# Expert scores by DMA to all partitions instead of by products, four up banks, downs three units behind

## The chip, the cores and the metric

The kernel runs on one core of a Trainium2 chip. The metric is the device time of one execution in microseconds. The engines are PE (matrix products, with PEld for its weight loads), DVE (elementwise work and reductions), ACT (activations and copies), POOL (general elementwise work) and SP (here it only issues DMAs). They run side by side and are ordered by semaphores.

## The reference

Two layers, each a cross attention followed by a mixture of experts, over x and a context of shape (128, 64, 128), which are 8192 tokens of width 128. Nothing of the first layer is touched. The part that the change touches is the last feed-forward block: eight experts with two chosen per token, hidden width 176, and a shared expert of the same width.

```python
scores = jax.nn.sigmoid((xf @ gate_w.T).astype(jnp.float32))
biased = scores + expert_bias
_, sel = jax.lax.top_k(biased, TOP_K)
top_scores = jnp.take_along_axis(scores, sel, axis=-1)
...
routed_in = (xf[token_ids] * scores_sorted[:, None]).astype(x.dtype)
h = _masked_grouped_mm(routed_in.astype(jnp.bfloat16), w_up.astype(jnp.bfloat16), onehot)
h = jnp.square(jax.nn.relu(h.astype(jnp.bfloat16)))
routed_out = _masked_grouped_mm(h.astype(jnp.bfloat16), w_down.astype(jnp.bfloat16), onehot)
hs = jnp.square(jax.nn.relu(xf @ shared_w_up.T))
shared_out = hs @ shared_w_down.T
out = combined.reshape(-1, TOP_K, dim).sum(axis=1) + shared_out
```

## The kernel before, in words

The kernel runs in stages with a barrier of all engines between them. The change is in the last two.

**The attention stage of the second layer** works in slots (`for s in range(N_SLOTS)`, 27 of them). Each slot advances 16 chunks of 512 tokens, each chunk in a different step of its work. The engines' programs are written out by hand: the order within a slot is the order of the calls. At its end a chunk's rows are normalised, turned by PE in the shared bank `turn_one`, stored in DRAM (`xeT_d`, L1430), and multiplied with the expert gate (`expert_gates`, L2010). ACT takes the exponential of the gate values into `sc` (`expert_exp`, L1700). Every fourth slot DVE does `routing(q)` (L1898 to L1919) for four chunks: the sigmoid, the two largest scores, a mask on all eight. The last four operations (L1916 to L1919) split the masked scores into three bf16 parts, `partsR`, which together hold the f32 value. `turn_one` is used in the order of the list `FILLS`; each fill waits until ACT has emptied the bank of the one before.

**The expert loop** goes through the 16 chunks c of 512 tokens. Expert hidden widths of 176 are packed: a pair of experts fills three units of 128 rows, 12 units (KE) for the eight experts, and the middle unit of three is two half products of one expert each. With two units of the shared expert (KS, f32) there are 14 steps `at` per chunk (KA), in the order `ORDER`: the shared ones are steps 6 and 10. One step is:

- PE: the up product of unit `at` into a PSUM bank (L2277, the halves L2274, the shared one L2270), from `xsc`, the chunk's rows scaled by the expert's scores, or from the unscaled rows `xeb`
- ACT: relu (L2172, shared L2175)
- DVE: the square (L2206, shared L2208)
- PE: the down product into the chunk's sum bank, four pieces of 128 tokens (L2245, shared L2248, eight pieces since f32 goes in two), done for unit `at - 2` behind the up of `at`

There are two up banks, two relu buffers and three square buffers. After step 2 DVE adds the residual to the sum of the chunk before (`output`, L2194), and SP stores it (L2144).

The scores have to lie along the free axis, the same on all 128 partitions, to scale the turned rows. For that, POOL copies the chunk's parts (L2154), PE transposes them after step 1 (L2224), ACT copies the result to `scT` (L2164), and at steps 4 to 11 PE multiplies it with a 0/1 matrix `pick` (L2231), which sums the three parts of one expert and spreads them over all partitions of a PSUM bank. DVE multiplies that bank with the rows into `xsc` for the next chunk (`scaled`, L2188). The scaling of chunk 0 stands ahead of the loop (`prologue`). SP loads the rows (`load_rows`, L2137) three chunks ahead.

## Time and profile before

| | us |
|---|---|
| median of 3 runs | 1692.35 (1689.44 to 1694.69) |
| the profiled execution | 1690.59 |
| its span, first to last instruction | 1688.8 |
| mean TensorE clock granted | 0.919 |
| busy over the span: PE / DVE / ACT / POOL | 1496.8 / 939.2 / 764.2 / 644.6 |
| expert loop, from its first load to the end | 1451.84 to 1688.8 |

The shares over the span are averages over stages that have nothing in common. What the change touches is the last seventh of the time, which needs its own reading: a table by stretches, and then the timeline of a single chunk.

### The profile page before, as it was taken

The numbers are of one execution on the slowest core, as the hardware profiler recorded it, in microseconds if no ns is written. First come the engines' busy times: TensorE is split into PE (matmuls) and PEld (weight loads), VectorE is DVE, ScalarE is ACT, GpSimd is POOL, SyncE is SP. The second block draws the span as 40 slices with busy tenths as digits, with TensorE's granted clock in tenths as the row PEclk, the third lists the DMA queues.
The fourth block names the chain that finished last, engine by engine and source line by source line (L and its number), as shares of the span: only waits on it lengthen the run. The fifth ranks groups of instructions, "written<-read, shape, count | busy, mean of one in ns | idle before, by whom it ended". The sixth has DMA issues, their size and how long they took to land. (4 is left out here: it accounts for less than half of the span.)

```text
span 1688.8 us, 32201 instructions
## 1 busy us (share of the span) xinstructions
PE 1496.8 (89%) x12045; PEld 990.7 (59%) x12106; DVE 939.2 (56%) x2548; ACT 764.2 (45%) x2003; POOL 644.6 (38%) x798
## 2 busy tenths in 40 slices
PE   5989999999978999979999958799988786699998
PEld 3545555555545666659888835566666665355554
DVE  5677777777664422223333324456556466588886
ACT  4756766676643222212222214444453433366665
POOL 2144344344331577734444443336444547000000
PEclk9999999999988999989999979998887665699999
DMA  4200111010006101022222122333332230011111
GB/s 143 86 27 20 33 34 31 20 33 14 14 1 237 35 29 36 29 59 69 82 65 85 42 73 94 107 104 108 115 95 91 71 100 20 32 38 39 38 38 32
DMA packets 115163, 102.15 MB, mean 60 GB/s; under 512 B 21640, under 2 KB 89908, under 8 KB 115008
## 3 DMA queue, kind: packets, MB, share of 16 engines
q1 hardware_dynamic: 108352, 89.49, 17.4%
q0 software_dynamic: 6656, 10.61, 2.0%
q8 instruction: 96, 1.57, 0.4%
q14 instruction: 59, 0.48, 0.1%
HBM read 58.18 MB, written 45.04 MB: 61 GB/s over the span
## 5 line engine op out<-in xcount | busy, mean ns | idle before, releaser
L741 PE MATMUL quad<-whhT,hT 128*128 128x384 f32 x384 | 154.8, 527 | 0.0
L891 POOL DMA_INDIRECT dispatched<-x2R,scatterR x128 | 125.0, 977 | 42.7 <-issue 41.0
L2172 ACT ACTIVATE relu<-quad 128x512 bf16<-128x512 f32 x192 | 110.9, 593 | 65.5 <-PE quad L2277 33.0
L1134 POOL DMA_INDIRECT choice_out<-eout,home x80 | 80.6, 1008 | 130.1 <-DVE eout L1176 117.9
L1001 DVE TENSOR_TENSOR hidden<-quad,silu 128x512 f32<-128x512 f32 x80 | 55.3, 692 | 134.6 <-ACT silu L905 134.1
L1185 DVE TENSOR_TENSOR ehid<-quad,esilu 128x512 f32<-128x512 f32 x80 | 55.3, 692 | 126.3 <-ACT esilu L1158 126.3
L1556 POOL TENSOR_TENSOR fac<-ms,minus_half 128x32 f32<-128x32 f32 x16 | 87.3, 5458 | 91.7 <-DVE ms L1857 91.7
L905 ACT ACTIVATE silu<-quad 128x512 f32<-128x512 f32 x80 | 47.8, 598 | 162.0 <-PE quad L1044 162.0
L1158 ACT ACTIVATE esilu<-quad 128x512 f32<-128x512 f32 x80 | 47.8, 597 | 161.3 <-PE quad L1210 161.3
L294 POOL TENSOR_SCALAR rs<-sq_sum 128x4 f32<-128x4 f32 x48 | 12.6, 262 | 251.3 <-ACT squares L389 251.3
L1033 PEld LDWEIGHTS pair_s<-shared_w,hidden 128*128 128x128 f32 x640 | 83.9, 191 | 38.6 <-issue 35.5
L2206 DVE TENSOR_TENSOR hid<-relu 128x512 bf16<-128x512 bf16 x192 | 80.8, 421 | 34.4 <-ACT relu L2172 32.4
L741 PEld LDWEIGHTS quad<-whhT,hT 128*128 128x128 f32 x384 | 67.1, 194 | 39.1 <-issue 13.7
L2188 DVE TENSOR_TENSOR xsc<-quad,xeb 128x512 bf16<-128x512 f32 x128 | 87.1, 683 | 4.7 <-DMA xeb<-expert_rows_turned 4.4
L1043 PE MATMUL quad<-x2TR,shared_w 128*128 128x512 f32 x160 | 83.9, 606 | 4.1 <-DMA shared_w<-in_L_ffn_su_dram 4.1
L1758 DVE SCALAR_TENSOR_TENSOR hm<-th,quad 128x512 f32<-128x512 f32 x48 | 33.0, 687 | 96.1 <-ACT th L1620 96.1
L2057 PEld LDWEIGHTS bank_t<-vaug,x2R 64*64 64x64 f32 x2048 | 75.2, 157 | 17.1 <-issue 16.5
L1033 PE MATMUL pair_s<-shared_w,hidden 128*128 128x128 f32 x640 | 84.5, 275 | 0.5 <-DVE hidden L1001 0.5
L1961 PE MATMUL quad<-x2TR,shared_w 128*128 128x512 f32 x96 | 58.8, 699 | 28.2 <-DVE hm L1758 16.7
L1210 PE MATMUL quad<-xgT,rg 128*128 128x256 f32 x320 | 83.2, 383 | 0.5 <-issue 0.5
L2154 POOL COPY parts<-partsR 128x96 bf16<-128x96 bf16 x16 | 4.3, 268 | 206.6 <-PE bank_t L2224 189.5
L1044 PE MATMUL quad<-x2TR,shared_w 128*128 128x512 f32 x160 | 82.9, 600 | 0.0
(327 smaller groups left out, 3671.6 us busy)
## 6 DMA issues: line engine op xcount, KB each, us to landing
choice_out<-clear SPq DMA_DIRECT2D x16, 512.0 KB, 9.3
gb<-choice_out SPq DMA_DIRECT2D x16, 512.0 KB, 3.9
dispatched<-x2TR SPq DMA_DIRECT2D x13, 400.0 KB, 4.8
xg<-dispatched SPq DMA_DIRECT2D x40, 130.0 KB, 2.2
pin<-in_ctx_dram SPq DMA_DIRECT2D x64, 64.0 KB, 2.4
xin<-in_x_dram SPq DMA_DIRECT2D x16, 256.0 KB, 2.8
xres<-in_x_dram SPq DMA_DIRECT2D x16, 256.0 KB, 2.9
ct<-in_ctx_dram SPq DMA_DIRECT2D x16, 256.0 KB, 3.0
```

What stands on the lines that cost most here:

```text
L741: nc.tensor.matmul(gates[:, j, P:4 * P], turned[:, j * P:(j + 1) * P], whhT[:], start=False, stop=False, skip_group_check=True)
L891: nc.gpsimd.indirect_dma_start(out=dispatched, out_offset=bass.IndirectOffsetOnAxis(ap=scatterR[:, k, t:t + 1], axis=0), in_=x2R[:, t, :], ...
L1033: last = nc.tensor.matmul(down_bank[b][:, t * P:(t + 1) * P], hidden[j % 2][:, t * P:(t + 1) * P], sd[:, j, :], start=(j == 0 and t == 0), ...
L1043: nc.tensor.matmul(gate_bank[j % 2][:], sg[:, j * P:(j + 1) * P], xT, start=True, stop=True)
L1044: nc.tensor.matmul(up_bank[j % 2][:], su[:, j * P:(j + 1) * P], xT, start=True, stop=True).then_inc(s_gu, 1)
L1134: nc.gpsimd.indirect_dma_start(out=choice_out, out_offset=bass.IndirectOffsetOnAxis(ap=home[r % GROUPS][:, t:t + 1], axis=0), in_=eout[r % ...
L1210: last = nc.tensor.matmul(bank[u][:, a * GROUP:(a + 1) * GROUP], w[r // GROUPS][:, j * P:(j + 1) * P], xgT[r % 2][:], start=True, stop=True)
L1556: nc.gpsimd.tensor_tensor(fac[:].rearrange("p (j h) -> p j h", h=NH), ms[:].rearrange("p (j h) -> p j h", h=NH), minus_half[:, 0:NH].unsqu ...
L2057: last = nc.tensor.matmul(u_one[half(q), at:at + HD + 1], cmat[b][half(q), part, frm:frm + 64], vaug[b][half(q), 2 * part + j, h, :], star ...
L2172: nc.scalar.activation(relu[k % 2][:], hid_bank[at % 2][:], ACT.Relu).then_inc(E_["relu"], 1)
L2188: nc.vector.tensor_tensor(xsc[b][:, e, :], spread_bank[e % 2][:], xeb[c % 3][:], ALU.mult).then_inc(E_["scaled"], 1)
L2206: nc.vector.tensor_tensor(hid[k % 3][:], relu[k % 2][:], relu[k % 2][:], ALU.mult).then_inc(E_["sq"], 1)
```

## The change

The three bf16 parts, `partsR`, `pick`, the transposes, the ACT copy and the spread products are gone. The masked scores stay f32 in one of two buffers `sc`. One slot after routing, PE turns the 128x128 block of four chunks in `turn_one`, ACT copies it to `score_rows`, and SP stores it in DRAM by chunk and expert with four DMAs. The attention stage gets one slot more (28). In the expert loop SP loads, for each chunk, two halves of four experts: 2048 f32 values (8 KB) from DRAM, the same for all 128 partitions (1 MB written). There are two buffers of each half. DVE scales from them. The spread banks serve as up banks, four in all, with three relu and four square buffers, and the down product is that of `at - 3`. The first up product of a unit waits only for the experts it needs. The residual is added after step 3.

```diff
+        scores_d = nc.dram_tensor("scores_by_expert", [CHUNKS, NE, CT, P], F32).ap()
+        d_scst = lasting_sem("scores_stored")
-        N_SLOTS = CHUNKS + GATED
+        N_SLOTS = ROUTED + 2 + CHUNKS - RC
+            FILLS += [("scores", group(s, ROUTED + 1, RC))] if group(s, ROUTED + 1, RC) >= 0 else []
+                def store_scores(q):
+                    sp.wait_ge(s_empty, filled("scores", q))
+                    for k in range(RC):
+                        rows = score_rows[CT * NE * k:CT * NE * (k + 1)]
+                        sp.dma_start(scores_d[RC * q + k].rearrange("e t n -> t e n"), rows).then_inc(d_scst, 16)
...
                 def expert_constants():
...
-                    nc.gpsimd.memset(pick[:], 0.0).then_inc(s_pick, 1)
-                    for part in range(3):
-                        pool.wait_ge(s_pick, part + 1)
-                        nc.gpsimd.affine_select(out=pick[:], in_=pick[:], compare_op=ALU.not_equal, fill=1.0, base=-NE * part,
...
                 def expert_exp(c):
+                    q = c // RC
                     act.wait_ge(s_fill, filled("egates", c))
-                    wait(act, s_parts, c // RC)
+                    if q >= 2:
+                        act.wait_ge(s_fill, filled("scores", q - 2))
...
+                def scores_out(q):
+                    act.wait_ge(s_fill, filled("scores", q))
+                    wait(act, d_scst, 16 * RC * q)
+                    nc.scalar.activation(score_rows[:], turn_one[:, 0:P], ACT.Identity).then_inc(s_empty, 1)
...
-                    done(nc.vector.tensor_tensor(sc[:], sc[:], ehit[:], ALU.mult))
-                    rows = partsR[:, RT * q:RT * q + RT, :]
-                    done(nc.vector.tensor_copy(rows[:, :, 0:NE], sc[:]))
-                    done(nc.vector.tensor_tensor(sc[:], sc[:], rows[:, :, 0:NE], ALU.subtract))
-                    done(nc.vector.tensor_copy(rows[:, :, NE:2 * NE], sc[:]))
-                    nc.vector.tensor_tensor(rows[:, :, 2 * NE:], sc[:], rows[:, :, NE:2 * NE], ALU.subtract).then_inc(s_parts, 1)
+                    nc.vector.tensor_tensor(scores[:], scores[:], ehit[:], ALU.mult).then_inc(s_scored, 1)
...
+                def turn_scores(q):
+                    pe.wait_ge(s_scored, q + 1)
+                    pe.wait_ge(s_empty, FILL["scores", q])
+                    nc.tensor.transpose(turn_one[:, 0:P], sc[q % 2][:].rearrange("p t e -> p (t e)"), identity[:]).then_inc(s_fill, 1)
...
+        scb = [[sb(f"scb{b}{h}", [P, HALF, CT, P]) for h in range(2)] for b in range(2)]
+        LAG, BANKS = 3, 4
-        relu = [sb(f"relu{k}", [P, W], BF16) for k in range(2)]; hid = [sb(f"hid{k}", [P, W], BF16) for k in range(3)]
+        relu = [sb(f"relu{k}", [P, W], BF16) for k in range(LAG)]; hid = [sb(f"hid{k}", [P, W], BF16) for k in range(LAG + 1)]
-        hid_bank, sum_bank = [bank_xn, bank_z], bank_s
+        hid_bank, sum_bank = [bank_r, bank_hn, bank_xn, bank_z], bank_s
-        OUT = 2
+        OUT = 3
...
+                def load_scores(c, h):
+                    if c >= 2:
+                        sp.wait_ge(E_["scaled"], NE * (c - 2) + HALF * h + HALF)
+                    sp.wait_ge(d_scst, 16 * RC * (c // RC) + 16 * RC)
+                    source = scores_d[c, HALF * h:HALF * h + HALF].rearrange("e t n -> (e t n)")
+                    sp.dma_start(scb[c % 2][h][:].rearrange("p e t n -> p (e t n)"),
+                                 source.rearrange("(o n) -> o n", o=1).to_broadcast([P, HALF * W])).then_inc(e_scores[c % 2][h], 16)
+                load_scores(0, 0)
+                load_rows(0)
+                load_scores(0, 1)
+                load_rows(1)
+                for h in range(2):
+                    load_scores(1, h)
+                load_rows(2)
                 for i in range(0, PAIRS):
                     for b in range(2):
+                        if 2 * i + b + 2 < CHUNKS:
+                            for h in range(2):
+                                load_scores(2 * i + b + 2, h)
                         sp.wait_ge(E_["out"], 2 * i + b + 1)
...
-                            wait(act, E_["sq"], KE * c + k - 1)
-                            nc.scalar.activation(relu[k % 2][:], hid_bank[at % 2][:], ACT.Relu).then_inc(E_["relu"], 1)
+                            wait(act, E_["sq"], KE * c + k + 1 - LAG)
+                            nc.scalar.activation(relu[k % LAG][:], hid_bank[(KA * c + at) % BANKS][:], ACT.Relu).then_inc(E_["relu"], 1)
...
-                    v.wait_ge(E_["spread"], NE * c + e + 1)
-                    nc.vector.tensor_tensor(xsc[b][:, e, :], spread_bank[e % 2][:], xeb[c % 3][:],
+                    if e % HALF == 0:
+                        v.wait_ge(e_scores[b][e // HALF], 16 * (c // 2) + 16)
+                    nc.vector.tensor_tensor(xsc[b][:, e, :], scb[b][e // HALF][:, e % HALF].rearrange("p t n -> p (t n)"), xeb[c % 3][:],
...
-                        wait(pe, E_["relu"], KA * c + at - 1)
+                        wait(pe, E_["relu"], KA * c + at + 1 - BANKS)
-                            pe.wait_ge(E_["scaled"], NE * c + NE)
+                        if k < KE:
+                            pe.wait_ge(E_["scaled"], NE * c + 2 * (k // 3) + 1 + (k % 3 > 0))
...
-                        if more and at == PARTS:
-                            scores_turned(c + 1)
-                        if more and SPREAD <= at < SPREAD + NE:
-                            spread(c + 1, at - SPREAD)
-                        if at >= 2:
-                            down(c, b, at - 2)
+                        if at >= LAG:
+                            down(c, b, at - LAG)
```

## Rows read from the trace of the kernel before

**Rows 1.** Busy time by stretch: PE, PEld, DVE, ACT, POOL, clock, DMA share, GB/s.
```profile
1554.10:1568.40 14.30, 13.84 (x99) 7.43 (x100) 11.62 (x25) 8.48 (x15) 0.27 (x1) 1.00 0.13 38
```

**Rows 2.** Timeline, PE, one chunk: start us, duration us, operation, [idle before it].
```profile
1552.74 0.41 PE L2274 MATMUL quad<-xsc,up_w 128*64 128x512 bf16 x2
1553.31 0.38 PE L2231 MATMUL quad<-scT,pick 24*128 24x512 bf16 x1 [0.17 <-DVE xsc L2188]
1553.63 1.16 PE L2248 MATMUL pair_s<-sdn,srelu 128*128 128x128 f32 x8
1554.62 0.38 PE L2277 MATMUL quad<-xsc,up_w 128*128 128x512 bf16 x1
1554.93 0.39 PE L2231 MATMUL quad<-scT,pick 24*128 24x512 bf16 x1
1555.25 0.40 PE L2245 MATMUL pair_s<-dn_w,hid 128*128 128x128 bf16 x4
1555.48 1.08 PE L2270 MATMUL quad<-xeb,sup 128*128 128x512 f32 x2
1556.49 0.39 PE L2231 MATMUL quad<-scT,pick 24*128 24x512 bf16 x1
...
1559.77 0.38 PE L2277 MATMUL quad<-xsc,up_w 128*128 128x512 bf16 x1
1559.99 0.39 PE L2245 MATMUL pair_s<-dn_w,hid 128*128 128x128 bf16 x4
...
1566.76 0.41 PE L2274 MATMUL quad<-xsc,up_w 128*64 128x512 bf16 x2
```

**Rows 3.** Timeline, DVE, the same chunk, steps 6 to 8.
```profile
1557.23 0.69 DVE L2208 TENSOR_TENSOR srelu<-srelu 128x512 f32<-128x512 f32 x1 [0.54 <-ACT srelu L2175]
1557.84 0.68 DVE L2188 TENSOR_TENSOR xsc<-quad,xeb 128x512 bf16<-128x512 f32 x1
1558.44 0.41 DVE L2206 TENSOR_TENSOR hid<-relu 128x512 bf16<-128x512 bf16 x1
1558.77 0.68 DVE L2188 TENSOR_TENSOR xsc<-quad,xeb 128x512 bf16<-128x512 f32 x1
```

**Rows 4.** Timeline, all engines, the last chunk's output before and its end.
```profile
1674.70 0.68 DVE L2194 TENSOR_TENSOR yout<-pair_s,x1R 128x512 f32<-128x512 f32 x1
...
1683.41 0.38 PE L2277 MATMUL quad<-xsc,up_w 128*128 128x512 bf16 x1
...
1683.83 0.60 ACT L2172 ACTIVATE relu<-quad 128x512 bf16<-128x512 f32 x1 [1.09 <-PE quad L2277]
...
1684.94 0.40 PE L2245 MATMUL pair_s<-dn_w,hid 128*128 128x128 bf16 x4 [0.70 <-DVE hid L2206]
1685.38 0.69 DVE L2194 TENSOR_TENSOR yout<-pair_s,x1R 128x512 f32<-128x512 f32 x1 [0.49 <-PE pair_s L2245]
```

**Rows 5.** Busy time by stretch, while three row loads of 256 KB run.
```profile
1454.00:1454.50 0.50, 0.47 (x2) 0.00 (x0) 0.00 (x0) 0.00 (x0) 0.00 (x0) 0.50 1.03 397
```

**Rows 6.** DMA issues: destination, source, queue, count, size, median us to landing.
```profile
wg_v<-_xattn_igate_kernel_dram SPq DMA_DIRECT2D x1, 4.0 KB, 1.6
...
bias_g<-_L_xattn_igate_bias_dram SPq DMA_DIRECT2D x1, 4.0 KB, 2.3
```

**Rows 7.** Timeline, the border between attention stage and expert loop.
```profile
1448.99 0.23 DVE L1916 CAST partsR<-sc 128x128 bf16<-128x128 f32 x1
...
1451.84 1.27 SPq L2137 DMA_DIRECT2D xeb<-expert_rows_turned  x3
...
1454.57 5.46 DVE L2188 TENSOR_TENSOR xsc<-quad,xeb 128x512 bf16<-128x512 f32 x8 [4.44 <-DMA xeb<-expert_rows_turned]
...
1461.36 1.04 DVE L2206 TENSOR_TENSOR hid<-relu 128x512 bf16<-128x512 bf16 x2 [1.33 <-ACT relu L2172]
```

**Rows 8.** Busy time by stretch, columns as in rows 1: the first chunk.
```profile
1464.00:1467.00 3.00, 3.00 (x15) 1.12 (x13) 2.15 (x5) 1.19 (x2) 0.00 (x0) 0.77 0.02 5
```

**Rows 9.** Who waited for the split's last operation, L1919: us, times.
```profile
  ACT sc L1700: 3.5, 2
```

More of the change, by code:

```diff
@@ L1472, in _ @@
                         load_arguments(s + 1 - ARGUED)
+                    if group(s, ROUTED + 1, RC) >= 0:
+                        store_scores(group(s, ROUTED + 1, RC))
                 for b in range(2):
@@ L1735, in _ @@
                         floors(group(s, TAIL))
+                    if group(s, ROUTED + 1, RC) >= 0:
+                        scores_out(group(s, ROUTED + 1, RC))
                     if s == 1:
@@ L2099, in _ @@
                         turn_floors(group(s, TAIL))
+                    if group(s, ROUTED + 1, RC) >= 0:
+                        turn_scores(group(s, ROUTED + 1, RC))
         end_phase()
         phase.append(ctx.enter_context(ExitStack()))
-        parts = sb("parts", [P, CT, 3 * NE], BF16); scT = sb("scT", [3 * NE, W], BF16)
+        HALF = NE // 2
+        scb = [[sb(f"scb{b}{h}", [P, HALF, CT, P]) for h in range(2)] for b in range(2)]
         xeb = [sb(f"xeb{k}", [P, W]) for k in range(3)]
         xsc = two("xsc", [P, NE, W], BF16)
-        relu = [sb(f"relu{k}", [P, W], BF16) for k in range(2)]; hid = [sb(f"hid{k}", [P, W], BF16) for k in range(3)]
+        LAG, BANKS = 3, 4
+        relu = [sb(f"relu{k}", [P, W], BF16) for k in range(LAG)]; hid = [sb(f"hid{k}", [P, W], BF16) for k in range(LAG + 1)]
         srelu = [sb(f"srelu{k}", [P, W]) for k in range(KS)]
         yout = two("yout", [P, CT, D])
-        names = "parts laid partsT scoresT spread scaled up relu sq shared_sq down out".split()
+        names = "scaled up relu sq shared_sq down out".split()
         E_ = {n: sem("e_" + n) for n in names}
         e_rows = [sem(f"e_rows_loaded{k}") for k in range(3)]
-        e_store = [sem(f"e_stored{b}") for b in range(2)]
-        small, spread_bank = bank_t[1], [bank_r, bank_hn]
-        hid_bank, sum_bank = [bank_xn, bank_z], bank_s
-        small_bf = small[:].bitcast(BF16)
+        e_store = [sem(f"e_stored{b}") for b in range(2)]; e_scores = [[sem(f"e_scores_loaded{b}{h}") for h in range(2)] for b in range(2)]
+        hid_bank, sum_bank = [bank_r, bank_hn, bank_xn, bank_z], bank_s
         ORDER = list(range(KE // 2)) + [KE] + list(range(KE // 2, 3 * KE // 4)) + [KE + 1] + list(range(3 * KE // 4, KE))
-        PARTS, PARTED, SPREAD = 1, 2, 4
-        OUT = 2
+        SPREAD = 4
+        OUT = 3
         def chunks_in_turn(eng, prologue, body):
@@ L2148, in _ @@
                     sp.wait_ge(e_store[b], 16 * PAIRS)
-            @block.gpsimd
-            def _(pool):
-                def lay_parts(c):
-                    wait(pool, E_["partsT"], c)
-                    nc.gpsimd.tensor_copy(parts[:], partsR[:, bass.ds(c * CT, CT), :]).then_inc(E_["laid"], 1)
-                lay_parts(0)
-                for c in range(1, CHUNKS):
-                    lay_parts(c)
             @block.scalar
             def _(act):
-                def scores_turned(c):
-                    act.wait_ge(E_["partsT"], c + 1)
-                    nc.scalar.activation(scT[:], small_bf[0:3 * NE, 0:W], ACT.Identity).then_inc(E_["scoresT"], 1)
                 def body(i, b, more):
@@ L2219, in _ @@
             def _(pe):
-                def scores_turned(c):
-                    wait(pe, E_["scoresT"], c)
-                    pe.wait_ge(E_["laid"], c + 1)
-                    for j in range(CT):
-                        last = nc.tensor.transpose(small_bf[0:3 * NE, j * P:(j + 1) * P], parts[:, j, :], ident_bf[:])
-                    last.then_inc(E_["partsT"], 1)
-                def spread(c, e):
-                    if e == 0:
-                        pe.wait_ge(E_["scoresT"], c + 1)
-                    wait(pe, E_["scaled"], NE * c + e - 1)
-                    nc.tensor.matmul(spread_bank[e % 2][:], pick[:, e, :], scT[:], start=True,
-                                     stop=True).then_inc(E_["spread"], 1)
                 def down(c, b, at):
@@ L2244, in down @@
                         if k < KE:
-                            last = nc.tensor.matmul(sum_bank[b][:, rows], hid[k % 3][:, rows], dn_w[:, k, :],
+                            last = nc.tensor.matmul(sum_bank[b][:, rows], hid[(KE * c + k) % (LAG + 1)][:, rows], dn_w[:, k, :],
                                                     start=(at == 0 and t == 0), stop=(at == KA - 1), skip_group_check=True)
@@ L2251, in down @@
                         last.then_inc(E_["down"], 1)
-                def prologue():
-                    scores_turned(0)
-                    for e in range(NE):
-                        spread(0, e)
                 def body(i, b, more):
@@ L2282, in body @@
                         up(at)
[L2283 to L2288 removed]
+                        if at >= LAG:
+                            down(c, b, at - LAG)
                         elif not (isinstance(c, int) and c == 0):
[L2290 to L2294 removed]
+                            down(c - 1, 1 - b, KA - LAG + at)
+                chunks_in_turn(pe, lambda: None, body)
+                for at in range(KA - LAG, KA):
+                    down(CHUNKS - 1, 1, at)
 _INS = ['x', 'ctx_1024', 'L0_xattn_Wq', 'L0_xattn_Wk', 'L0_xattn_Wv', 'L0_xattn_slot_norm_w', 'L0_xattn_input_norm_w',
```

39 lines of the change are left out of this document (13 added, 26 removed).

## The prediction

> **What bounds the kernel now.** I looked first at the table of stretches. In the expert loop's steady state, PE is busy 13.84 of 14.3 us, DVE 11.62, ACT 8.48, POOL 0.27, the clock is granted in full, and DMA moves 38 GB/s [rows 1]. So PE is nearest to full, and the question is how much of that is work. The timeline of one chunk answers it. From one up product of step 8 to the same one a chunk later is 1566.76 - 1552.74 = 14.02 us [rows 2]. There are 16 chunks, so each 0.1 us per chunk is worth 1.6 us.
>
> What a PE operation costs is the distance to the next start, not its duration. In rows 2:
> - a bf16 up followed by a down: 1559.99 - 1559.77 = 0.22
> - a bf16 up followed by a spread product: 1554.93 - 1554.62 = 0.31
> - the spread itself: 1555.25 - 1554.93 = 0.32
> - four bf16 downs: 1555.48 - 1555.25 = 0.23
> - a shared f32 up: 1556.49 - 1555.48 = 1.01 with a spread behind it, so about 0.92 without one
> - eight pieces of a shared f32 down: 1554.62 - 1553.63 = 0.99
> - an up in two halves: 1553.31 - 1552.74 = 0.57, of it 0.17 the spread's wait for its bank and 0.09 for the change to a spread, so 0.31
>
> DVE, too, goes by distances [rows 3]: an expert scaling costs 0.60 (1557.84 to 1558.44), a square 0.33 (1558.44 to 1558.77), a shared square 0.61 (1557.23 to 1557.84). Adding the residual is another 128x512 f32 operation, 0.61.
>
> **Part 1: no spreads, no transposes.** A chunk loses 8 spread products and 4 small transposes. What is left on PE: 8 ups x 0.22 + 4 x 0.31 + 2 x 0.92 + 12 downs x 0.23 + 2 x 0.99 = 1.76 + 1.24 + 1.84 + 2.76 + 1.98 = 9.6 us. ACT loses one copy and keeps 14 x 0.60 = 8.4. DVE loses nothing, as the scaling still reads two f32 operands. A source in PSUM took 0.60; the shared square, f32 from SBUF only, takes 0.61 [rows 3], so I change nothing. DVE: 12 x 0.33 + 2 x 0.61 + 8 x 0.60 + 0.61 = 10.6 us. **DVE becomes the bound**, at 10.6 against PE's 9.6.
>
> **Part 2: four banks, lag of three.** The end of the last chunk shows the chain of one step [rows 4]: up to relu 0.42, relu to down 1.11 (the square between them), down to output 0.44. Now PE must not run more than 3 steps ahead of DVE. I walked the 14 steps from the moment T0 when DVE ends its last scaling. Steps 4 to 11 carry a scaling each and cost DVE 0.93 (1.21 for the two shared ones), in all 8.0 us: ACT (0.60) and PE keep ahead there. The six steps without one (12, 13, 0 to 3) cost DVE 0.33 each, less than ACT's 0.60. ACT has a lead of at most three buffers: relus of 12, 13 and 0 are ready, relu 1 ends at T0 + 1.2 (its up product stands behind a shared down of 0.99), relus 2 and 3 at 1.8 and 2.4. DVE does step 3 at 2.4 rather than 1.65, then adds the residual and is at step 4 at 3.35. Stall: 0.73. Period 8.0 + 3.35 = 11.4 us, against 14.03: **2.65 less per chunk, x 14 chunks (1 to 14) = 37.1 us.** Bounds: 10.6 (no stall, 48 us saved), and 12.5 (another 0.1 us at each of 11 steps, 21 us saved).
>
> **Part 3: the loads of the scores.** Each chunk loads 2 x 1.05 MB to all partitions, each partition reading the same 8 KB of DRAM. Together with 0.26 MB of rows and 0.26 MB of output that is 2.6 MB per 11.4 us, 230 GB/s. The trace shows 397 GB/s with the engines full for 256 KB loads [rows 5], so the bytes fit in 6.6 us. They are issued at step 3 of chunk c for steps 4 to 11 of chunk c + 1, and their buffers were freed in chunk c - 1: nothing waits long on SP, and behind them stand only the output's store and the row load, due two chunks later. What the trace does not show is a large load with one source for all partitions. The nearest rows are 4 KB ones: the bias, a broadcast, landed in 2.3 us; the gate weight, the same bytes from different places, in 1.6 [rows 6]. 128 repeated reads cost 0.7 us more. If that is a price per row, a half costs 2.6 + 0.7 = 3.3 us, and 2 x 3.3 + 1.3 (the other 0.5 MB) = 7.9 of 11.4: hidden. If it is a price per 32 bytes, a half costs 256 x 0.7 = 180 us. I take the price per row, since a half has 128 pieces like the load that showed it, and keep the other end as a rival. DMA becomes the bound below 2.1 MB / (11.4 - 1.3) = 208 GB/s, and the change loses below 2.1 / (14.03 - 1.3) = 165 GB/s.
>
> The Trainium skill, "DMA: Bandwidth & Descriptors", section "Latency and other measured facts", speaks against this part: streams of partitions that hit the same HBM channels in lock-step fell to about half the rate (214 to 103 GB/s, a copy). No row of this trace shows it; the 397 GB/s come from rows in sequence. Halved, 397 would be 199 GB/s, a period of 2.1 / 0.199 + 1.3 = 11.9 us, and a time some 7 us over my forecast: a small form of the rival below.
>
> **Part 4: the border of the stages.** Before, routing's last operations, a split into three bf16 parts, take from 1448.99 to about 1450.13 and the first load goes out at 1451.84 [rows 7], so the barrier costs 1.7. Now the split falls (-1.15), and behind it stand a transpose (0.45), a copy (0.3) and four stores issued by SP (0.42 each: three loads issue in 1.27 [rows 7]), 1.7 more: the border comes 1.4 later, at 1453.2. The first scaling came 2.73 after the issue of 256 KB (0.66 at 397 GB/s), so 2.07 is fixed; for 1.05 MB + 0.26 MB it is 2.07 + 3.3 = 5.4. Four scalings run to 1461.0, the second half lands at 1453.2 + 8.0 = 1461.2, four more end at 1463.7: the first square is 2.3 us later than 1461.36 [rows 7]. Against that, chunk 0 starts with four up products and three relus done and saves a steady chunk's 2.65, less what PE loses while its clock is still 1.2 GHz (granted 0.77 between 1464 and 1467, [rows 8]; I expect the rise some 3 us later). Sum 0, between -3 and +4.
>
> **Part 5: the attention stage.** Routing loses four operations in each of four groups (1.15 each), and the exponential of a new group no longer waits for routing: that was 3.5 us in two waits [rows 9]. New are a transpose, an ACT copy and a turn of the shared bank per group (about 1 us each), with SP waiting for the slot's end and then issuing four stores. SP's key, query and argument loads for the next slot stand behind it, about 2 us late. The two POOL constants of the spreads fall; POOL waited after them. I book 0, from -4 to +4.
>
> **Part 6: the end.** The last chunk has no scalings. From the output before the last to the last it took 1685.38 - 1674.70 = 10.7 us [rows 4]. Now PE's steps 4 to 13 sum to 7.7 us, and about 1.0 of the final chain is not beside them: 8.7, so 2.0 us saved. The 3.4 us from the last output's start to the end of the span stay.
>
> **Sum.** 37.1 + 2.0 = 39.1 us off the profiled execution, which took 1690.6 (span 1688.8 and 1.8 around it): 1651.5. The median of the runs is 1.8 above it, so the forecast is **1653 us**. Its own range: 1642 (no stall) to 1668.
>
> **Rivals.**
> - *Partly eaten*: DMA between 165 and 208 GB/s, or PE, ACT and DVE mesh worse than walked (period 12.5 to 14). 14 x 0.0 to 1.5 us saved, and the 2.0 of the end: 1669 to 1690. For it: engines at 8.4, 9.6 and 10.6 us are close to one another, and a walk misses small waits. Against: the deeper buffers. 0.17.
> - *The broadcast is slow*, and the kernel slower: one 8 KB source read by 16 engines is served at less than 165 GB/s, and DVE waits for scores at steps 4 and 8 of each chunk. At 100 GB/s a period is 21 + 1.3 = 22.3 us, 15 x 8.3 = 124 us longer, 1817 us. For it: the slow 4 KB broadcasts. Against: 16 engines can be at different places in 8 KB. 0.14.
> - *The clock drops*: PE, now busy 9.6 of 11.4 us, is granted 1.2 GHz in the loop, as it was up to 1464 [rows 8]. PE would then need 9.6 x 1.8 = 17 us a chunk, 45 us more than before, 1737. For it: PE is less full than now. Against: the walk leaves it no gap over about 1 us. 0.05.
> - *Nothing comes of it*, within 0.3% (5 us, what a measurement of this kernel can tell): 0.04.
>
> The forecast itself has 0.60. Faster 0.60 + 0.17 = 0.77, same 0.04, slower 0.14 + 0.05 = 0.19. The range for 8 in 10 goes from 1642 to 1695: it leaves out the slow broadcast and the clock.
>
> **What would show it.** Right: steady yout operations 11.4 us apart, DVE busiest, the period's stall on squares that wait for relus in the light steps, DMA near 230 GB/s with a share of 0.6, scalings waiting for scores only at the start, clock 1.00. Wrong: DVE scaling waits for the scores' DMA in each chunk, with a DMA share near 1.0 below 208 GB/s; or a scaling well over 0.68 us; or PE still above 13 us a chunk.

## The result and the profile after

The changed kernel takes 1644.49 us in the median of four runs (1642.02 to 1646.54); the kernel before, in four runs on the same chip, 1690.89 (1687.38 to 1694.69). That is **46 us less by the medians**. The ratio of the runs is 0.9712, 95% interval 0.9685 to 0.9739: **2.9% faster**. The forecast was 1653, its own range 1642 to 1668.

The profiled execution took 1646.54 us, its span 1644.8, 44.0 less than before. First the stretches of the expert loop; the columns are those of [rows 1].

```profile
1480.00:1623.00 143.00, 130.36 (x1057) 82.76 (x1075) 139.06 (x295) 95.90 (x178) 0.00 (x0) 1.00 0.63 236
1552.00:1563.00 11.00, 9.96 (x83) 6.25 (x83) 10.70 (x24) 7.54 (x14) 0.00 (x0) 1.00 0.61 229
1559.00:1560.00 1.00, 1.00 (x6) 0.47 (x5) 1.00 (x4) 0.00 (x0) 0.00 (x0) 1.00 1.00 426
1464.00:1467.00 3.00, 3.00 (x13) 1.50 (x12) 1.99 (x4) 1.09 (x2) 0.00 (x0) 0.50 1.04 429
```

In [rows 1] PE was the full engine, at 13.84 of 14.3 us. Now it is DVE, at 139.06 of 143 us, and PE has gaps. The clock stays at 1.00, and DMA moves 236 GB/s with a share of 0.63. The third row lies wholly inside a load of scores: 426 GB/s at a share of 1.00. The last row is the first chunk, with the DMA engines full: the clock is half throughout, where [rows 8] had 0.77 in the same stretch. In this trace it rises to full at 1467.6, in the one before at 1465.4.

The timeline of DVE over one chunk shows where its time goes (start us, duration us, operation, count). It answers to [rows 3]; the last line is ACT in the same stretch.

```profile
1554.97 0.68 DVE L2208 TENSOR_TENSOR yout<-pair_s,x1R 128x512 f32<-128x512 f32 x1
1555.57 0.42 DVE L2220 TENSOR_TENSOR hid<-relu 128x512 bf16<-128x512 bf16 x1
1555.90 0.68 DVE L2202 TENSOR_TENSOR xsc<-scb,xeb 128x512 bf16<-128x512 f32 x1
1556.51 0.42 DVE L2220 TENSOR_TENSOR hid<-relu 128x512 bf16<-128x512 bf16 x1
1556.84 0.68 DVE L2202 TENSOR_TENSOR xsc<-scb,xeb 128x512 bf16<-128x512 f32 x1
1557.44 0.68 DVE L2222 TENSOR_TENSOR srelu<-srelu 128x512 f32<-128x512 f32 x1
...
1563.60 2.67 DVE L2220 TENSOR_TENSOR hid<-relu 128x512 bf16<-128x512 bf16 x6
1566.18 0.68 DVE L2208 TENSOR_TENSOR yout<-pair_s,x1R 128x512 f32<-128x512 f32 x1
1563.61 3.26 ACT L2187 ACTIVATE relu<-quad 128x512 bf16<-128x512 f32 x6 [1.23 <-PE quad L2273]
```

From one residual addition to the next it is 1566.18 - 1554.97 = 11.21 us. Steps 4 to 11 take 1563.60 - 1555.57 = 8.03. The six light steps with the addition take 11.21 - 8.03 = 3.18; without a stall they would take 6 x 0.33 + 0.61 = 2.6. In that place six squares stand in 2.67 us, while a square costs 0.33 where it waits for nothing (1555.57 to 1555.90). Taken singly, they start at 1563.60, 1563.94, 1564.27, 1564.80, 1565.35 and 1565.84: the first three find their relus done and stand 0.33 apart, the last three come 0.53, 0.55 and 0.49 behind each other. ACT's six relus run in 3.26 us, one each (3.26 - 0.60) / 5 = 0.53: in the second half of the light steps DVE goes at ACT's pace. ACT had stood idle for 1.23 us before, until PE's up product was there.

Both traces can be cut at the same events: GpSimd's sixteen factor operations (L1556 before, L1564 after; one per chunk of the attention stage), the first load of the loop, and the residual additions.

| stretch | before | after | difference |
|---|---|---|---|
| start to the first factor operation (code all but the same) | 1123.32 | 1124.57 | +1.2 |
| first to sixteenth factor operation | 301.06 | 297.19 | -3.9 |
| to the loop's first load | 27.46 | 30.07 | +2.6 |
| to the first output | 26.69 | 24.65 | -2.0 |
| first to fifteenth output (14 chunks) | 196.17 | 156.97 | -39.2 |
| fifteenth to sixteenth | 10.68 | 7.90 | -2.8 |

The sum is -44.0. The first row can't be told from chance. Eleven traces of this study have the attention stage as changed, with the same code up to there, and in them the first factor operation starts anywhere from 1123.9 to 1131.9; in the three with the stage as before, which also makes the constants of the spreads there, it is 1123.3 to 1125.8. So the time of one run says little about a microsecond or two, and what follows goes by stretches.

### The profile page after: what moved, and what is told of

The parts are those of the page before. It is cut to its first block and busy times, and to the rows that moved or that the text cites. A ratio compares the mean times of both kernels' runs of the same rounds, so it can differ in the third digit from the quotient of the medians.

```text
span 1644.8 us, 31998 instructions
## 1 busy us (share of the span) xinstructions
PE 1442.6 (88%) x11861; PEld 979.1 (60%) x11918; DVE 926.4 (56%) x2531; ACT 750.9 (46%) x1991; POOL 636.2 (39%) x778
## 5 line engine op out<-in xcount | busy, mean ns | idle before, releaser
L1564 POOL TENSOR_TENSOR fac<-ms,minus_half 128x32 f32<-128x32 f32 x16 | 87.4, 5460 | 93.2 <-DVE ms L1867 93.2
L2187 ACT ACTIVATE relu<-quad 128x512 bf16<-128x512 f32 x192 | 105.2, 596 | 33.2 <-PE quad L2273 18.8
L2202 DVE TENSOR_TENSOR xsc<-scb,xeb 128x512 bf16<-128x512 f32 x128 | 86.9, 683 | 11.0 <-DMA xeb<-expert_rows_turned 11.0
L1210 PE MATMUL quad<-xgT,ru 128*128 128x256 f32 x320 | 83.0, 382 | 0.0
L2245 PEld LDWEIGHTS pair_s<-dn_w,hid 128*128 128x128 bf16 x768 | 54.3, 99 | 47.7 <-issue 23.0
```

What stands on the lines that cost most here:

```text
L1210: last = nc.tensor.matmul(bank[u][:, a * GROUP:(a + 1) * GROUP], w[r // GROUPS][:, j * P:(j + 1) * P], xgT[r % 2][:], start=True, stop=True)
L1564: nc.gpsimd.tensor_tensor(fac[:].rearrange("p (j h) -> p j h", h=NH), ms[:].rearrange("p (j h) -> p j h", h=NH), minus_half[:, 0:NH].unsqu ...
L2187: nc.scalar.activation(relu[k % LAG][:], hid_bank[(KA * c + at) % BANKS][:], ACT.Relu).then_inc(E_["relu"], 1)
L2202: nc.vector.tensor_tensor(xsc[b][:, e, :], scb[b][e // HALF][:, e % HALF].rearrange("p t n -> p (t n)"), xeb[c % 3][:], ALU.mult).then_inc ...
L2245: last = nc.tensor.matmul(sum_bank[b][:, rows], hid[(KE * c + k) % (LAG + 1)][:, rows], dn_w[:, k, :], start=(at == 0 and t == 0), stop=(a ...
```

## The experiments

In each trace the loop's period is the figure to look at first: the distance between residual additions. In the steady loop it repeats to 0.02 us within a trace, but for runs 5 and 7, where it varies.

**1 and 2. What the loads bring, what the banks, what the lag.** Both keep the DMA loads of the scores. `loads_only` undoes the second half of the change (banks, buffers, lag, and the place of the output), `loads_banks4` all of that but the banks.

```diff
-        LAG, BANKS = 3, 4
-        OUT = 3
+        LAG, BANKS = 2, 2        (loads_banks4: LAG, BANKS = 2, 4)
+        OUT = 2
```

> The changed kernel with two up banks, two relu buffers and the down products two units behind, as before the change; scores by DMA. Theory: the gain is the PE work that fell (14.0 to 9.6 us a chunk), and depth only keeps DVE from waiting in the steps without a scaling and at the shared units. DVE then waits some 0.8 us more a chunk: period about 12.0 us instead of 11.21, time about 1656. Rival (it is the depth that brings the gain): period 13.3 or more, 1675 or more.

> The changed kernel with four up banks but two relu buffers and down products two units behind. Theory: banks let PE run ahead over the shared units, but PE still stands behind a down product of a square that DVE has only just made, and ACT has one buffer less: period 11.4 to 11.8 us, 1648 to 1653. Rival (banks alone are enough): 11.2 us, within 1 us of the changed kernel's loop.

Measured: 1660.92 and 1660.54 us. Residual additions of the first, of the second, and their busy time by stretch in that order:

```profile
1489.37 0.69 DVE L2208 TENSOR_TENSOR yout<-pair_s,x1R 128x512 f32<-128x512 f32 x1
1501.35 0.68 DVE L2208 TENSOR_TENSOR yout<-pair_s,x1R 128x512 f32<-128x512 f32 x1
1500.00:1600.00 100.00, 91.09 (x707) 53.13 (x704) 93.17 (x193) 67.13 (x118) 0.00 (x0) 1.00 0.56 214
```

```profile
1488.99 0.68 DVE L2208 TENSOR_TENSOR yout<-pair_s,x1R 128x512 f32<-128x512 f32 x1
1500.97 0.68 DVE L2208 TENSOR_TENSOR yout<-pair_s,x1R 128x512 f32<-128x512 f32 x1
1500.00:1600.00 100.00, 89.57 (x705) 52.70 (x702) 93.32 (x193) 66.11 (x119) 0.00 (x0) 1.00 0.57 215
```

The period is 11.98 us in both. The loads by themselves (with the finer wait of the first up products, which both keep) are worth 14.03 - 11.98 = 2.05 us a chunk, as expected; two more banks are worth nothing with a lag of two; the longer lag, with its third relu and fourth square buffer and the output a step later, is worth 11.98 - 11.21 = 0.77 more. My expectation for the banks alone was wrong, and its rival too. What I take from it, though no run takes lag and buffers apart: a lead in ups is of no use while the next down is two units behind and the relus have two buffers.

**3. The lag without the loads.** The kernel before, spreads kept, with three up banks, three relu and four square buffers, a lag of three and the output after step 3 (shortened):

```diff
-        hid_bank, sum_bank = [bank_xn, bank_z], bank_s
+        hid_bank, sum_bank = [bank_xn, bank_z, bank_t[0]], bank_s     (LAG = BANKS = 3)
...
-        OUT = 2
+        OUT = 3
...
-                        if at >= 2:
-                            down(c, b, at - 2)
+                        if at >= LAG:
+                            down(c, b, at - LAG)
```

> The kernel before, spreads by products kept, with three up banks and three relu buffers instead of two and the downs three units behind instead of two (the third bank is one that the routing stage used). Theory (before, TensorE was the bound with its 14.0 us a chunk, and depth alone can't help it): the period stays between 13.7 and 14.05 us, the last interval falls by at most 2 us, time 1683 to 1691. Rival (the lag of three, which brought 0.77 us a chunk with the loads in place, brings the same without them): the period falls to about 13.2 us, time about 1679.

Measured: 1686.88 us.

```profile
1493.06 0.69 DVE L2195 TENSOR_TENSOR yout<-pair_s,x1R 128x512 f32<-128x512 f32 x1
1507.02 0.68 DVE L2195 TENSOR_TENSOR yout<-pair_s,x1R 128x512 f32<-128x512 f32 x1
1500.00:1600.00 100.00, 96.31 (x678) 51.01 (x691) 78.92 (x164) 61.00 (x108) 1.90 (x7) 1.00 0.13 38
```

The period is 13.96 us, as expected: depth alone brings 0.07. Before, PE's work was the bound, and the slack that the lag gives is worth something only once DVE has become the narrow engine. The last interval is 7.90 us here too, so the 2.8 us at the end belong to the lag and to the output standing one step later, not to the loads: with the loads and a lag of two it is 10.67.

**4 and 5. The loads.** `distinct` fills the score buffers from 1 MB of different addresses of the context instead of 8 KB repeated (the scaled rows are then not the ones wanted). The edit shown is that of `distinct`, shortened. `double` loads each half twice, the second time into a buffer that nobody reads.

```diff
-                    source = scores_d[c, HALF * h:HALF * h + HALF].rearrange("e t n -> (e t n)")
+                    source = rows_of_ctx[(2 * c + h) % 4]        (128 rows of 8 KB, each its own)
```

> The changed kernel, but each score load reads 1 MB of different addresses (context rows stand in for the scores, so the experts' part of the output is another) instead of 8 KB repeated for all partitions. Theory: a repeated source costs nothing, the price was per byte: median landing stays at 6.9 us within 0.3, first load 4.8 us, period 11.21, time within 3 us of 1644.5. Rival (repetition costs, and is only hidden): landing shorter by 1 us or more and a DMA share below 0.55 instead of 0.63. A second rival: repetition helps, landing longer by 1 us.

> The changed kernel with each score load issued twice, the second time into a buffer that nobody reads: 4.2 + 0.5 = 4.7 MB a chunk. Theory: the DMA engines move about 410 GB/s when full, so a chunk takes 11.5 us of DMA against 11.21 of DVE: DMA becomes the bound, period 11.5 to 12.0, time 1650 to 1656, DMA share near 1.0. Rival (the loads had little slack, SP or the queue was near its limit): period over 13 us, 1670 or more. If the loop doesn't move at all (11.2), the engines move more than 420 GB/s.

Measured: 1647.94 and 1652.38 us. DMA issues (count, size, median us to landing) of the changed kernel, then of `distinct`, then of `double` with a stretch of it:

```profile
scb<-scores_by_expert SPq DMA_DIRECT2D x32, 1024.0 KB, 6.9
```

```profile
scb<-in_ctx_dram SPq DMA_DIRECT2D x32, 1024.0 KB, 7.2
1500.00:1600.00 100.00, 91.61 (x750) 57.56 (x748) 97.46 (x206) 66.95 (x125) 0.00 (x0) 1.00 0.65 237
```

```profile
scb<-scores_by_expert SPq DMA_DIRECT2D x32, 1024.0 KB, 12.6
dump<-scores_by_expert SPq DMA_DIRECT2D x32, 1024.0 KB, 11.2
1500.00:1600.00 100.00, 91.41 (x749) 57.06 (x746) 96.74 (x205) 67.33 (x125) 0.00 (x0) 1.00 1.02 418
```

One source for all partitions has no price: the period is 11.21 us with either source, and the repeated load lands 0.3 us sooner. With twice the loads, 418 GB/s at a share of 1.02, the DMA engines are full and the mean period still is only (1639.28 - 1479.39) / 14 = 11.42: ten of the fourteen lie between 11.22 and 11.27, the other four between 11.42 and 12.18. I had expected 11.5 to 12.0. At that rate the 2.62 MB of a chunk need 6.3 us of 11.2. This is what shuts out the rival of the slow broadcast. The Trainium skill, "DMA: Bandwidth & Descriptors", section "Latency and other measured facts", has the fall from 214 to 103 GB/s for copies whose rows lie 4 MiB apart in HBM, and calls the lock-step behind it an inference. No run here has such rows, so the page did not speak against this load: neither the shared source nor 128 rows of 8 KB showed a halving.

**6. Is DVE the bound?** From chunk 2 on each scaling takes 256 of the 512 columns; the other half is left out.

```diff
+                    n = W if c < 2 else W // 2
-                    nc.vector.tensor_tensor(xsc[b][:, e, :], ...
+                    nc.vector.tensor_tensor(xsc[b][:, e, 0:n], ...
```

> The changed kernel, but from chunk 2 on each scaling works on 256 of the 512 columns (the other half of the scaled rows is left out, all else runs as before). Theory (VectorE is the bound): a scaling costs 0.60 us from start to start; with half the columns about 0.35, so VectorE falls from 10.7 to about 8.7 us a chunk and the period follows it down until TensorE's 9.96 busy us hold it: 10.0 to 10.4 us, some 12 to 17 us off the time (about 1630). Rival (the waits between the engines or the loads set the period, and VectorE is only near): the period stays above 11.0 us and the time within 4 us of the changed kernel's 1646.

Measured: 1635.9 us in one run, whose loop began 4.6 us later than the changed kernel's.

```profile
1491.67 0.68 DVE L2209 TENSOR_TENSOR yout<-pair_s,x1R 128x512 f32<-128x512 f32 x1
1501.76 0.68 DVE L2209 TENSOR_TENSOR yout<-pair_s,x1R 128x512 f32<-128x512 f32 x1
1500.00:1600.00 100.00, 99.21 (x819) 63.66 (x832) 89.13 (x230) 74.49 (x139) 0.00 (x0) 1.00 0.69 259
```

The period falls by 1.12 us to 10.09, and PE stands at 99%: DVE was the bound, and PE is next, 10% under it.

**7. Part of DVE's work on GpSimd.** GpSimd does the scalings of experts 3 and 7 (the edit without its waits).

```diff
+            @block.gpsimd
+            def _(pool):
...
+                    for e in BY_POOL:        # (3, 7)
...
+                        nc.gpsimd.tensor_tensor(xsc[b][:, e, :], scb[b][e // HALF][:, e % HALF]..., xeb[c % 3][:], ALU.mult)
...
-                        if more and SPREAD <= at < SPREAD + NE:
+                        if more and SPREAD <= at < SPREAD + NE and at - SPREAD not in BY_POOL:
```

> The changed kernel, but GpSimd does the scalings of experts 3 and 7 (two of eight), started when the up products of the chunk before last are done, so most of a chunk early. Theory (VectorE is the bound, and its share of the path is what the scalings cost): VectorE loses 2 x 0.60 us and the period falls by 0.8 to 1.2 us, to 10.0 to 10.4, with TensorE next; time about 1631 to 1636. Rival (GpSimd and VectorE slow each other when both read SBUF as f32): a GpSimd scaling takes 2 us or more and VectorE's own scalings and squares, 0.68 us and 0.42 us now, get longer in that time; the period stays at 11.2 or grows, time 1645 or more.

Measured: 1655.04 us median of four runs, ratio to the kernel before 0.9771 (0.9713 to 0.9830), period mostly 11.75 us. The interval overlaps the changed kernel's (0.9685 to 0.9739), but the loop is clearly slower: its fourteen periods take 162.40 us in the trace, 5.4 more than the 156.97 of the changed kernel. The timeline of DVE, then POOL, in one chunk:

```profile
1554.73 0.69 DVE L2219 TENSOR_TENSOR xsc<-scb,xeb 128x512 bf16<-128x512 f32 x1
1555.33 2.64 DVE L2238 TENSOR_TENSOR hid<-relu 128x512 bf16<-128x512 bf16 x4
1558.29 1.76 DVE L2238 TENSOR_TENSOR hid<-relu 128x512 bf16<-128x512 bf16 x3 [0.31 <-ACT relu L2204]
1555.08 1.46 POOL L2193 TENSOR_TENSOR xsc<-scb,xeb 128x512 bf16<-128x512 f32 x1 [7.73 <-PE quad L2295]
1557.57 1.53 POOL L2193 TENSOR_TENSOR xsc<-scb,xeb 128x512 bf16<-128x512 f32 x1 [1.03 <-DMA scb<-scores_by_expert]
L2238 DVE TENSOR_TENSOR hid<-relu x192: 408/415/1530, 1462.7 to 1647.0; 128x512 bf16<-128x512 bf16 x192
```

Four squares behind each other should take 3 x 0.33 + 0.42 = 1.4 us; beside POOL's operation they take 2.64. The median of a square is still 415 ns and the longest 1530 ns (last line: min/median/max): one square of the run stands still until POOL is done. POOL's first operation ends at 1555.08 + 1.46 = 1556.54; the first of the four squares started at 1555.33 and ended only at 1556.83. The usual period grew by 0.54 us although 2 x 0.60 us of scalings were gone, so the two POOL operations cost 1.7 us a chunk. The Trainium skill, "SBUF — State Buffer", section "Who interferes with whom", says that a VectorE instruction with two SBUF inputs contends with a GpSimd one that reads SBUF and that the loser blocks in full; this trace agrees, with its 1530 ns. The rival that I had written down (both get slower) was right in its sign and wrong in its form.

**8. Part of DVE's work on ACT.** The squares of the two shared units go to ACT, right behind their relus; the waits of DVE that move with them are left out below.

```diff
                             nc.scalar.activation(srelu[k - KE][:], hid_bank[...][:], ACT.Relu).then_inc(E_["relu"], 1)
+                            act.wait_ge(E_["relu"], KA * c + at + 1)
+                            nc.scalar.activation(srelu[k - KE][:], srelu[k - KE][:], ACT.Square).then_inc(E_["shared_sq"], 1)
...
-                        else:
-                            nc.vector.tensor_tensor(srelu[k - KE][:], srelu[k - KE][:], srelu[k - KE][:],
-                                                    ALU.mult).then_inc(E_["shared_sq"], 1)
...
```

> The changed kernel, but the squares of the two shared units go from VectorE to ScalarE (an activation Square right behind the relu of the same unit). Theory (VectorE is the bound, ScalarE has room): VectorE loses 2 x 0.60 us a chunk, to 9.5; ScalarE, with a relu every 0.53 us, goes from 7.5 to about 8.6; the period falls to what TensorE needs, 10.09 us as in the run with half scalings, or a little over: 10.1 to 10.3 us, 13 to 15 us off, median about 1631. Rival (ScalarE is on the path of the light steps and its extra 0.6 us is felt behind each shared unit, with a table load between relu and square as its worst form): the period stays over 10.9 us, or rises with table loads to 12 and more, time 1642 or more.

Measured: **1629.56 us** median of six runs (1623.40 to 1633.16), ratio to the kernel before on its chip 0.9620 (0.9596 to 0.9644), clear of the changed kernel's 0.9685 to 0.9739. It beats both kernels.

```profile
1485.55 0.68 DVE L2210 TENSOR_TENSOR yout<-pair_s,x1R 128x512 f32<-128x512 f32 x1
1495.56 0.68 DVE L2210 TENSOR_TENSOR yout<-pair_s,x1R 128x512 f32<-128x512 f32 x1
1500.00:1600.00 100.00, 98.57 (x826) 64.50 (x840) 96.96 (x210) 87.05 (x160) 0.00 (x0) 1.00 0.70 264
L2192 ACT ACTIVATE srelu<-srelu 128x512 f32<-128x512 f32 x20 | 12.6, 630 | 0.6
```

The period is 10.01 us; the square costs ACT 0.63 us, twice a chunk, and the idle time before all twenty is 0.6 us in sum, so no table load stands between. PE, DVE and ACT are now at 99, 97 and 87%.

**9 and 10. The border.** `one_store` lays the scores out so that a group of four chunks is stored by one DMA instead of four. `act_shared_small` is `act_shared` with the first chunk's rows loaded first and its scores in four loads of two experts.

```diff
-                    for k in range(RC):
-                        rows = score_rows[CT * NE * k:CT * NE * (k + 1)]
-                        sp.dma_start(scores_d[RC * q + k].rearrange("e t n -> t e n"), rows).then_inc(d_scst, 16)
+                    sp.dma_start(scores_d[RC * q:RC * q + RC].rearrange("k t e n -> (k t e) n"), score_rows[:]).then_inc(d_scst, 16)
```

> The changed kernel, but the scores lie in DRAM by chunk, tile, expert and token, so that a group's scores are stored by one DMA instead of four; the loads to all partitions then have pieces of 2 KB instead of 8 KB, and the scaling reads its scores in four runs of 128. Theory (the four stores in a row of SyncE, 2.47 us from 1447.19, are what the border gained): the border from the turned scores to the first load of scores shortens by about 1.9 us, the expert loop's period stays 11.2 us, time about 1643 to 1646. Rival (the size of the pieces, or the four runs, have a price): loads land over 1 us later at the median than 6.9 us, or a scaling takes over 0.75 us; the period rises above 11.5 us.

> The same as act_shared, and the first chunk's loads in another order and size: its rows first, then its scores in four loads of two experts each instead of two loads of four. Theory (the first scaling waits for 1.05 MB of scores and 0.26 MB of rows, 5.45 us from the first load's issue): with 0.26 MB of rows and 0.52 MB of scores it starts about 1.3 us earlier and the first output comes 0.5 to 1.3 us earlier; the period as in act_shared. Rival (TensorE's granted clock, half until 1467 us, and the landing of the last scores set the first output, not the first scaling): the first scaling comes earlier, the first output by less than 0.3 us.

Measured: 1651.77 us in one run, and 1631.79 (1626.96 to 1637.61, five runs). The border in the changed kernel, then in `one_store` (SPq is SP issuing), then in `act_shared_small`:

```profile
1446.02 0.29 DVE L1925 TENSOR_TENSOR sc<-sc,ehit 128x128 f32<-128x128 f32 x1
1447.19 2.47 SPq L1454 DMA_DIRECT2D scores_by_expert<-score_rows  x4
1451.83 0.33 SPq L2157 DMA_DIRECT2D scb<-scores_by_expert  x1
1457.28 5.01 DVE L2202 TENSOR_TENSOR xsc<-scb,xeb 128x512 bf16<-128x512 f32 x8 [10.96 <-DMA xeb<-expert_rows_turned]
```

```profile
1451.23 0.29 DVE L1923 TENSOR_TENSOR sc<-sc,ehit 128x128 f32<-128x128 f32 x1
1452.39 0.32 SPq L1452 DMA_DIRECT2D scores_by_expert<-score_rows  x1
1454.67 0.37 SPq L2155 DMA_DIRECT2D scb<-scores_by_expert  x1
1462.28 1.90 DVE L2200 TENSOR_TENSOR xsc<-scb,xeb 128x512 bf16<-128x512 f32 x3 [10.76 <-DMA xeb<-expert_rows_turned]
scb<-scores_by_expert SPq DMA_DIRECT2D x32, 1024.0 KB, 9.0
```

```profile
1459.60 0.33 SPq L2151 DMA_DIRECT2D xeb<-expert_rows_turned  x1
1464.31 1.29 DVE L2216 TENSOR_TENSOR xsc<-scb,xeb 128x512 bf16<-128x512 f32 x2 [10.22 <-DMA scb<-scores_by_expert]
```

Busy time by stretch of the changed kernel, then of `one_store`:

```profile
1500.00:1600.00 100.00, 90.87 (x742) 57.81 (x755) 97.27 (x206) 67.37 (x126) 0.00 (x0) 1.00 0.64 238
```

```profile
1500.00:1600.00 100.00, 91.23 (x739) 57.86 (x752) 97.28 (x207) 66.95 (x125) 0.00 (x0) 1.00 0.78 235
```

From routing's last operation to the first load it is 5.8 us in the changed kernel and 3.4 with one store: 2.4 us won. But the loads, now in 2 KB pieces, land in 9.0 us instead of 6.9, so the first scaling starts 7.6 us after the first load instead of 5.4, and all is given back: from that last operation to the first output it is 30.5 us in both. The period stays at 11.21, and a scaling that reads four runs of 128 takes 684 ns, as before: in the steady loop the dearer load is hidden, at the border it isn't. With the rows first, the first scaling starts 4.7 us after the first load (5.6 in `act_shared`), yet the first output comes 24.40 us after it instead of 24.46. The rival forecast this: what comes after the first scaling sets that output. Two things are candidates, the last scores (waits of 0.74 and 0.30 us at the next loads) and PE at half clock, which rises 15.4 us after the first load here and 15.8 us after it in `act_shared`; their shares weren't taken apart.

**11 and 12. The attention stage.** It became 3.9 us shorter, of it 2.9 between the seventh and the eighth factor operation. `before_sc2` is the kernel before with two buffers for the scores, so that the exponential doesn't wait for routing; `with_split` is the changed kernel with four operations of the split's forms put back into routing.

```diff
(before_sc2)
-                    wait(act, s_parts, c // RC)
+                    wait(act, s_parts, c // RC - 1)
(with_split)
+                    done(nc.vector.tensor_copy(cut[:, :, 0:NE], bi[:]))
+                    done(nc.vector.tensor_tensor(bi[:], bi[:], cut[:, :, 0:NE], ALU.subtract))
+                    done(nc.vector.tensor_copy(cut[:, :, NE:2 * NE], bi[:]))
+                    done(nc.vector.tensor_tensor(cut[:, :, 2 * NE:], bi[:], cut[:, :, NE:2 * NE], ALU.subtract))
```

> The kernel before with two buffers for the routing's scores, so that the exponential of a new group no longer waits until routing of the group before has written its last part; all else as before. Theory (this wait, not the four operations less on VectorE, made the attention stage shorter): from the seventh to the eighth of GpSimd's factor operations (1266.97 to 1301.04 in the kernel before, 34.1 us; 31.2 us in the changed one) it takes 31.5 us or less. Rival (the four operations that routing lost did it): it stays at 33 us or more. The expert loop's period is 14.03 us by both.

> The changed kernel, but routing does four more operations on VectorE ahead of its last one, of the forms and sizes of the split into three parts that fell away (two casts, two subtractions, 1.15 us a group); the exponential still doesn't wait for routing. Theory (the run of before with two score buffers took 33.67 us from the seventh to the eighth of GpSimd's factor operations, so the wait was not it, and the four operations on VectorE's path are): the stretch, 31.15 us in the changed kernel, is 33 us or more here, and from the first to the sixteenth factor operation it takes about 299 to 300 us instead of 297.2. Rival (neither: the stretch got shorter by how the matmuls and SyncE's loads lie after the change): it stays within 0.5 us of 31.15. The expert loop's period is 11.21 us by both.

Measured: 1696.48 and 1652.95 us, one run each. Starts of the factor operations, from the timelines:

| | 1st to 16th | 7th to 8th |
|---|---|---|
| before | 301.06 | 34.07 |
| before with three banks (same stage) | 299.04 | 33.60 |
| before_sc2 | 300.46 | 33.67 |
| changed | 297.19 | 31.15 |
| with_split | 298.77 | 31.11 |

Both of my theories fell. Without its wait the exponential brings 0.4 us in that stretch at most, as much as lies between two runs of the same stage; the four operations put back cost nothing there. Over the stage they may cost something: 298.8 in one run, where ten traces with the stage as changed (`one_store` among them) lie between 296.3 and 297.6. But two traces of the same stage, before and before with three banks, are themselves 2.0 us apart. So the 3.9 us are uncertain too: the three traces with the stage as before have 300.2 in the mean, the ten 297.2, which is 3.0 less. Of that the four operations may explain about 1.6, and what made the one stretch shorter stays open. What is left of the differences there (one fill more of the shared bank, SP's four stores, no constants on POOL, PE's clock, granted 0.81 in that stretch before and 0.85 after) I didn't take apart; the clock alone isn't it, since before with three banks had 0.85 as well and took 33.60.

## Why the prediction was right

**What bounds the loop** (part 1). Right: PE before, DVE after, shown by runs 1, 3 and 6: taking work from PE shortened the loop of the kernel before and depth didn't, and taking work from DVE shortened that of the changed one. DVE's own 10.6 us hold: 8.03 against 8.0 in the heavy steps, and a scaling with both operands in SBUF starts 0.60 us after the one before, as from PSUM. PE's 9.6 us were too low. Its period where it is the bound is 10.0 to 10.1 us (runs 6 and 8), so adding up single distances missed 0.4 us. Most of it lies at the ups in two halves, four a chunk. In the changed kernel:

```profile
1563.40 0.39 PE L2245 MATMUL pair_s<-dn_w,hid 128*128 128x128 bf16 x4
1563.72 0.41 PE L2270 MATMUL quad<-xsc,up_w 128*64 128x512 bf16 x2
1564.07 0.40 PE L2245 MATMUL pair_s<-dn_w,hid 128*128 128x128 bf16 x4
1564.31 0.38 PE L2273 MATMUL quad<-xsc,up_w 128*128 128x512 bf16 x1
```

A down ahead of the halves takes 0.32 us instead of 0.23, and the halves 0.35 instead of 0.31: 4 x 0.13 = 0.5 us. The sum had no term for the change from a down to the halves. It cost nothing, as DVE lay above.

**The walk through the lag of three** (part 2). Its mechanism is what the trace shows: relus hold up the squares in the light steps. Its term was mis-sized: I gave ACT 0.60 us a relu, its duration, where it takes one every 0.53 us. The walk had the square of step 3 start 2.4 us after the last scaling; it starts 1565.84 - 1563.60 = 2.24 after it. The stall is 3.18 - 2.6 = 0.58 us instead of 0.73, the period 11.21 instead of 11.4, and 14 chunks saved 39.2 us instead of 37.1.

**The loads** (part 3). Hidden, as forecast. "A price per row" of 0.7 us, taken from the 4 KB bias, doesn't exist for this load: distinct rows took longer, not shorter. I had inferred it from two single loads [rows 6]; the error stayed without effect, under a cover of 3.5 us. The 397 GB/s of [rows 5] was the row that counted, and 418 to 429 was reached.

**The border** (part 4). Forecast +1.4 for the first load, measured +2.6 (the third row of the table). The terms that failed are the issue of the stores, four in 2.47 us, 0.62 each, where I had taken the 0.42 of row loads [rows 7], and the way from the last issue to the first load, 1451.83 - 1449.66 = 2.2 us instead of 1.7. Since the attention stage was done sooner, the load still went out at 1451.83, when it did before. The first scaling came 5.4 us after it, as forecast. The first output came 2.0 us sooner after that load, although it stands one step later. Border and first chunk together are +0.6, forecast 0.

**The attention stage** (part 5). Booked 0, measured -3.9 between its factor operations in this pair of traces, some 3 over all of them. The 3.5 us of [rows 9] looked like the candidate, and run 11 shows that taking this wait away brings next to nothing: what had waited was late next elsewhere.

**The end** (part 6). -2.8 instead of -2.0. The reason that I gave (no scalings in the last chunk) isn't it; run 3 has the same 7.90 us with all spreads in place. It is the lag, with the output a step later.

**The rivals.** The slow broadcast is shut out by runs 4 and 5, the falling clock by 1.00 in all stretches of the steady loop, the partly eaten gain by the period. In the profiled execution the forecast missed 44.0 - 39.1 = 4.9 us of the gain: 2.1 in the period, 0.8 at the end and 3.9 in the attention stage, less 0.6 at border and first chunk and 1.2 of chance at the start. The rest of the 8.5 us between 1653 and 1644.49 is the median, 1.8 us above the profiled execution before and 2.0 below it after.

## What to carry to other kernels

Work out each engine's sum per period before and after: a deeper pipeline was worth 0.07 us a chunk while PE was the bound and 0.77 once DVE was, so the same edit has to be judged after the one that moves the bound. Take the pace of an engine from the distance of starts behind each other, not from durations; it decided the size of the only stall here. And when the new bound is known, look for the engine with room that doesn't share anything with it: two squares a chunk on ACT gave 15 us, two scalings a chunk on GpSimd made the loop 5.4 us longer.

## What the runs showed of the hardware

- A load in which all 128 partitions read the same 8 KB of DRAM ran at 426 GB/s with the DMA engines full. A load of 1 MB landed in 6.9 us in the median, the first one in 4.8; with 128 different rows it was 7.2 and 4.8.
- The same MB in 2 KB pieces took 9.0 us, with a DMA share of 0.78 instead of 0.64 for the same bytes.
- DVE squares, which have two SBUF inputs, stood still until a GpSimd scaling that reads SBUF was done (415 ns in the median, 1530 at the longest); the GpSimd scaling took 1.27 to 1.77 us against DVE's 0.68.
- DVE and ACT started a new 128x512 operation before the last one's recorded end: f32 every 0.60 us at 0.68 each, bf16 every 0.33 at 0.42 on DVE, a relu every 0.53 at 0.60 on ACT.
- What SP needs to issue a transfer doesn't go by its rows alone: four stores of 32 rows of 512 B into turned places took 0.62 us each, one store of all 128 such rows 0.32, the row loads of 256 KB 0.42.
- The start of the attention stage lies up to 8.0 us apart between eleven traces with identical code up to there, more than any effect outside the loop that this change had.
